# Later gathers, contexts four steps at a time, and running sums from two f32r halves in a one-layer language-model tower

**Profiler page.** How to read it: one execution, slowest core, us unless ns; L and a number is a source line. 1 busy time by engine, 2 the same in 40 slices (tenths; PEclk the granted TensorE clock), 3 DMA queues, 4 the chain that set the end, 5 groups by cost and what they waited for, 6 DMA issues and landing times.

```text
span 782.9 us, 21108 instructions
## 1 busy us (share of the span) xinstructions
PE 724.3 (93%) x7047; PEld 648.5 (83%) x7047; DVE 579.6 (74%) x1307; ACT 582.7 (74%) x1643; POOL 130.9 (17%) x205
## 2 busy tenths in 40 slices
PE   1378999999999999999999999999999999999964
PEld 0267888889989898889989898999989898999753
DVE  3345688777777887787777887777777887877763
ACT  2177888788888888788888887787888887787710
POOL 7210111111011111111111111111111111100010
PEclk9989999999999999999999999999999999999987
DMA  5231222332333222332333222333233222322000
GB/s 136 94 95 61 89 82 83 96 108 97 100 103 107 85 73 84 107 104 97 94 107 107 78 77 87 107 102 99 94 107 107 71 80 90 107 95 95 15 13 28
DMA packets 56015, 69.67 MB, mean 89 GB/s; under 512 B 6768, under 2 KB 41648, under 8 KB 55984
## 3 DMA queue, kind: packets, MB, share of 16 engines
q1 hardware_dynamic: 52048, 60.48, 22.6%
q0 software_dynamic: 3072, 8.39, 5.4%
q10 hardware_dynamic: 864, 0.40, 0.3%
HBM read 10.52 MB, written 8.39 MB: 24 GB/s over the span
## 4 chain that ended last, share of the span: by engine, by line
PE 77%; issue 12%; DVE 3%; DMA 3%; ACT 2%; SPq 2%; POOL 1%; ACTq 0%; POOLq 0%; DVEq 0%
PE ps_g L624 41%; PE ps_t L696 12%; PE ps_c L624 8%; PE ps_s L624 7%; PE ps_g L673 6%; PE ps_g L722 3%; SPq L234 1%; DMA q_stack<-q_low 1%; DMA gb_row<-in_gate_b 1%; ACT probs L338 1%; DMA raw<-in_woT 0%; SPq L239 0%; POOL rs L286 0%; DVE raw L452 0%; DVE xTl L494 0%
## 5 line engine op out<-in xcount | busy, mean ns | idle before, releaser
L338 ACT ACTIVATE probs<-ps_s,neg_max 128x128 f32<-128x128 f32 x1024 | 295.4, 386 | 80.6 <-DVE neg_max L486 80.6
L486 DVE TENSOR_REDUCE neg_max<-ps_s 128x4 f32<-128x512 f32 x256 | 176.3, 689 | 139.8 <-PE ps_s L624 137.1
L347 ACT COPY probsT<-ps_t 128x512 f32<-128x512 f32 x256 | 153.2, 599 | 50.0 <-PE ps_t L696 49.2
L696 PE MATMUL ps_t<-ident,probs 128*128 128x128 f32 x1024 | 154.8, 274 | 5.0 <-ACT probsT L347 4.9
L624 PE MATMUL ps_s<-k_stack,q_stack 128*128 128x256 f32 x512 | 124.3, 325 | 7.9 <-DMA q_stack<-q_low 7.9
L696 PEld LDWEIGHTS ps_t<-ident,probs 128*128 128x128 f32 x1024 | 119.7, 142 | 6.8 <-ACT probs L338 3.4
L286 POOL TENSOR_TENSOR rs<-ve,neg_half 128x2 f32<-128x2 f32 x32 | 22.1, 691 | 443.2 <-DVE ve L513 443.2
L624 PEld LDWEIGHTS ps_s<-k_stack,q_stack 128*128 128x128 f32 x512 | 78.2, 193 | 8.8 <-DMA q_stack<-q_low 8.8
L624 PE MATMUL ps_c<-probsT,v_aug 128*32 128x128 f32 x2048 | 83.1, 280 | 0.3 <-ACT probsT L347 0.3
L277 POOL DMA_INDIRECT x_emb<-in_emb,id_col x64 | 65.3, 1020 | 37.5 <-PE ps_g L673 21.7
L624 PEld LDWEIGHTS ps_c<-probsT,v_aug 128*32 128x32 f32 x2048 | 48.3, 109 | 17.9 <-ACT probsT L347 0.6
(11 more groups left out here) (120 smaller groups left out, 1783.9 us busy)
## 6 DMA issues: line engine op xcount, KB each, us to landing
k_stack<-k_high SPq DMA_DIRECT2D x128, 128.0 KB, 2.4
q_stack<-q_high SPq DMA_DIRECT2D x64, 256.0 KB, 2.5
k_stack<-k_low SPq DMA_DIRECT2D x64, 128.0 KB, 2.3
q_stack<-q_low SPq DMA_DIRECT2D x32, 256.0 KB, 2.5
out<-y SPq DMA_DIRECT2D x32, 256.0 KB, 2.1
x_emb<-in_emb,id_col POOLq DMA_INDIRECT x64, 3.6
raw<-in_wkT SPq DMA_DIRECT2D x1, 256.0 KB, 3.2
raw<-in_wqT SPq DMA_DIRECT2D x1, 256.0 KB, 4.6
```

What stands on the lines that cost most here:

```text
L338: last = nc.scalar.activation(probs[s % 2][:, j], ps_s[s % 2][:, j * SEQ:j * SEQ + SEQ], ACT.Exp, bias=neg_max[s % 2][:, j:j + 1])
L347: nc.scalar.copy(probsT[st % 4][:], ps_t[:]).then_inc(act_pT, 1)
L486: nc.vector.tensor_reduce(neg_max[s % 2][:], ps_s[s % 2][:].rearrange("p (h k) -> p h k", h=HPS), axis=AX.X, op=ALU.max, negate=True).then ...
L696: last = nc.tensor.transpose(ps_t[:, j * SEQ:j * SEQ + SEQ], probs[st % 2][:, j], ident[:])
```

**Timings so far.**

- median of three runs: 786.07 us (785.45 to 786.98)
- profiled execution: 785.01 us, its span 782.9 us
- TensorE matmuls busy: 724.3 us, 93% of the span
- VectorE busy: 579.6 us, 74%
- ScalarE busy: 582.7 us, 74%
- GpSimd busy: 130.9 us, 17%
- granted TensorE clock, mean over the run: 0.98
- one steady turn (transposes of step 5 at 400.71 and 422.76 us): 22.05 us

**Task.**

```python
h = emb[x]                                            # tokens
q, k, v = split(h @ Wq.T + bq), split(h @ Wk.T + bk), split(h @ Wv.T + bv)
attn = softmax(einsum('bhqd,bhkd->bhqk', q, k) / sqrt(16))
h = merge(einsum('bhqk,bhkd->bhqd', attn, v)) @ Wo.T + bo
n = layernorm(h)
Bu = (n @ B_w.T) @ C_w.T
s = exclusive_scan(a=sigmoid(log_decay), b=Bu)        # sum over earlier tokens i of decay**i * Bu[i]
h = h + sigmoid(n @ gate_w.T + gate_b) * s
h = h + layernorm(h) @ sign(weight).T
```

**Modification.** Three parts. On GpSimd the gathers of pair t+2 are issued behind the second layer norm's power instead of between the two powers, and the id copies behind the first. The contexts of four steps are made in one visit, at steps 2 and 6, instead of two steps at steps 0, 2, 4 and 6; there are eight buffers of turned probabilities in place of four. GpSimd rounds `state_in` to f32r and subtracts to get the low half, and the running sums are two f32r matmuls, one for each half, with the 0/1 matrix `earlier` as f32r too.

```diff
@@ -77,7 +77,8 @@
         powers = sb("powers", [P, C, SEQ])
 
         powers_tok = sb("powers_tok", [P, D])
-        earlier = sb("earlier", [P, SEQ])
+        earlier_raw, earlier = sb("earlier_raw", [P, SEQ]), sb("earlier", [P, SEQ], f32r)
+        ones_col = sb("ones_col", [P, 2])
 
         gb_row, gb_high, gb_parts = sb("gb_row", [P, D]), sb("gb_high", [P, D], f32r), sb("gb_parts", [P, D], f32r)
         one_of_each = sb("one_of_each", [P, SEQ], f32r)
@@ -103,7 +104,7 @@
         v_aug = [sb(f"v_aug{p}", [P, 2, HEADS, VW]) for p in range(2)]
         neg_max = [sb(f"neg_max{p}", [P, HPS]) for p in range(2)]
         probs = [sb(f"probs{p}", [P, HPS, SEQ]) for p in range(2)]
-        probsT = [sb(f"probsT{p}", [P, HPS, SEQ]) for p in range(4)]
+        probsT = [sb(f"probsT{p}", [P, HPS, SEQ]) for p in range(8)]
         ctx_raw = [sb(f"ctx_raw{b}", [P, 4, SEQ]) for b in range(2)]
         inv_sum = sb("inv_sum", [P, 2, HEADS])
         ctx_tok = sb("ctx_tok", [P, 2, D])
@@ -116,6 +117,7 @@
         xn1, xn2 = sb("xn1", [P, 2, D]), sb("xn2", [P, 2, D])
         gate_tanh = sb("gate_tanh", [P, 2, D])
         state_in = sb("state_in", [P, 2, D])
+        state_high, state_low = (sb(f"state_{n}", [P, 2, D], f32r) for n in ("high", "low"))
         gated = sb("gated", [P, 2, D])
         y = [sb(f"y{p}", [P, 2, D]) for p in range(2)]
 
@@ -165,6 +167,7 @@
         dve_ctxlo = sem("dve_ctxlo")
         dve_klo, dve_qlo, dve_xlo, dve_xn1lo, dve_xn2lo = (sem("dve_klo"), sem("dve_qlo"), sem("dve_xlo"),
                                                            sem("dve_xn1lo"), sem("dve_xn2lo"))
+        state_highs, state_lows = sem("state_highs"), sem("state_lows")
         dve_in, dve_gated, dve_y = sem("dve_in"), sem("dve_gated"), sem("dve_y")
 
         block = ctx.enter_context(nc.Block())
@@ -251,11 +254,14 @@
             nc.gpsimd.affine_select(out=ident[:], in_=ident[:], compare_op=ALU.not_equal, fill=1.0, base=0,
                                     pattern=[[-1, P]], channel_multiplier=1).then_inc(const_ready, 1)
             nc.gpsimd.memset(neg_half[:], -0.5).then_inc(const_step, 1)
-            nc.gpsimd.memset(earlier[:], 1.0).then_inc(bias_made, 1)
+            nc.gpsimd.memset(earlier_raw[:], 1.0).then_inc(bias_made, 1)
             pool.wait_ge(bias_made, 1)
-            nc.gpsimd.affine_select(out=earlier[:], in_=earlier[:], compare_op=ALU.is_ge, fill=0.0, base=-1,
+            nc.gpsimd.affine_select(out=earlier_raw[:], in_=earlier_raw[:], compare_op=ALU.is_ge, fill=0.0, base=-1,
                                     pattern=[[1, SEQ]], channel_multiplier=-1).then_inc(bias_made, 1)
-            pool.wait_ge(const_step, 2)
+            pool.wait_ge(bias_made, 2)
+            nc.gpsimd.tensor_copy(earlier[:], earlier_raw[:]).then_inc(bias_made, 1)
+            nc.gpsimd.memset(ones_col[:], 1.0).then_inc(const_step, 1)
+            pool.wait_ge(const_step, 3)
             pool.wait_ge(ids_ready, 1)
 
             def copy_ids(pair, par):
@@ -279,16 +285,25 @@
                         bass.IndirectOffsetOnAxis(ap=id_col[par][b][:], axis=0)).then_inc(gathered[par][b], 16)
 
             def turn(t, par):
-                copy_ids(t + 2, par)
+                if exists(t - 3):
+
+                    await_event(pool, dve_in, 1, t - 3, 1)
+                    await_event(pool, pe_sums, 1, t - 4, 1)
+                    nc.gpsimd.tensor_tensor(state_high[:], state_in[:], ones_col[:].unsqueeze(2).to_broadcast([P, 2, D]),
+                                            ALU.mult).then_inc(state_highs, 1)
+                    await_event(pool, state_highs, 1, t - 3, 1)
+                    nc.gpsimd.tensor_tensor(state_low[:], state_in[:], state_high[:].bitcast(fp32),
+                                            ALU.subtract).then_inc(state_lows, 1)
                 if exists(t - 2):
                     await_event(pool, dve_ve1, 1, t - 2, 1)
                     await_event(pool, dve_xn1, 2, t - 3, 2)
                     nc.gpsimd.tensor_tensor(rs1[:], ve1[:], neg_half[:], ALU.pow).then_inc(rs1_done, 1)
-                gather(t + 2, par)
+                copy_ids(t + 2, par)
                 if exists(t - 3):
                     await_event(pool, dve_ve2, 1, t - 3, 1)
                     await_event(pool, dve_xn2, 2, t - 4, 2)
                     nc.gpsimd.tensor_tensor(rs2[:], ve2[:], neg_half[:], ALU.pow).then_inc(rs2_done, 1)
+                gather(t + 2, par)
                 if isinstance(t, int) and t < 0:
                     nc.gpsimd.memset(k_stack[par][:].bitcast(fp32), 0.0).then_inc(zeroed, 1)
                     nc.gpsimd.memset(q_stack[par][:].bitcast(fp32), 0.0).then_inc(zeroed, 1)
@@ -343,12 +358,8 @@
                     pair, st = before(t, s, 2)
                     if exists(pair):
                         await_event(act, pe_pT, STEPS, pair, st + 1)
-                        await_event(act, pe_pv, STEPS, *after_four(pair, st))
-                        nc.scalar.copy(probsT[st % 4][:], ps_t[:]).then_inc(act_pT, 1)
-
-                def after_four(pair, st):
-                    p4, s4 = before(pair, st, 4)
-                    return p4, s4 + 1
+                        await_event(act, pe_pv, STEPS, pair - 1, st + 1)
+                        nc.scalar.copy(probsT[st][:], ps_t[:]).then_inc(act_pT, 1)
 
                 def move_ctx(pair, b):
                     if exists(pair):
@@ -609,7 +620,7 @@
                 maxima(7)
                 if exists(t - 2):
                     await_event(dve, pe_state, 1, t - 2, 1)
-                    await_event(dve, pe_sums, 1, t - 3, 1)
+                    await_event(dve, state_lows, 1, t - 3, 1)
                     nc.vector.tensor_tensor(state_in[:], g0[:].rearrange("p (b d) -> p b d", b=2),
                                             powers_tok[:].unsqueeze(1).to_broadcast([P, 2, D]),
                                             ALU.mult).then_inc(dve_in, 1)
@@ -638,7 +649,7 @@
                 last = nc.tensor.transpose(ps_t[:, c * P:c * P + P], powers[:, c], ident[:])
             last.then_inc(powers_turned, 1)
             pe.wait_ge(powers_made, 3)
-            pe.wait_ge(bias_made, 2)
+            pe.wait_ge(bias_made, 3)
             pe.wait_ge(bias_step, 4)
             pe.wait_ge(act_prep, 3)
 
@@ -698,7 +709,7 @@
 
                 def context(s):
 
-                    for back in (4, 3):
+                    for back in (6, 5, 4, 3):
                         pair, st = before(t, s, back)
                         if not exists(pair):
                             continue
@@ -712,7 +723,7 @@
                             await_event(pe, act_ctx, 2, pair, 1)
                         for j in range(HPS):
                             last = mm(ps_c[VW * j:VW * j + VW, g * SEQ:g * SEQ + SEQ],
-                                      v_aug[vp][:, b, g * HPS + j], probsT[st % 4][:, j])
+                                      v_aug[vp][:, b, g * HPS + j], probsT[st][:, j])
                         last.then_inc(pe_pv, 1)
 
                 def context_rows(b, dst):
@@ -732,7 +743,7 @@
                 def attention(s):
                     turn_probs(s)
                     scores(s)
-                    if s % 2 == 0:
+                    if s in (2, 6):
                         context(s)
 
 
@@ -752,8 +763,9 @@
 
                 attention(2)
                 if exists(t - 3):
-                    await_event(pe, dve_in, 1, t - 3, 1)
-                    mm(g3[:], earlier[:], state_in[:].rearrange("p b d -> p (b d)")).then_inc(pe_sums, 1)
+                    await_event(pe, state_lows, 1, t - 3, 1)
+                    mm(g3[:], earlier[:], state_high[:].rearrange("p b d -> p (b d)"), True, False)
+                    mm(g3[:], earlier[:], state_low[:].rearrange("p b d -> p (b d)"), False, True).then_inc(pe_sums, 1)
                 if exists(t + 1):
                     for b in range(2):
                         await_dma(pe, gathered[1 - par][b], t + 1, 1 - par)
```

**Estimate beforehand.** Besides the matmul queue, two chains over ScalarE and VectorE were taken to bind almost as tightly. Per turn -0.65 + 0.45 + 0 + 0.45 = +0.25 us, 8 us over some 31 turns: 793 us, range 779 to 802.

**Effect.** New time over old: 1.0126, so slower.

The kernel takes 796.12 us (median of ten runs, 792.95 to 798.58) against 785.90 us before (782.41 to 786.98): ratio 1.0126, 95% interval 1.0104 to 1.0147, so 1.3% slower. The profiled execution took 795.47 us.

A forecast was written before the change was run, and what follows sets the result against it.

The forecast's parts named there:

- Step 0: Taking the visit to the contexts out of this step brings the scores of step 2 forward by about 0.65 us.
- Step 2: The longer visit here delays ScalarE's copy of ctx_raw, and through it the key projection, by 0.45 us.
- Step 4: The visit taken out gains nothing: VectorE waits for the scores, then works without a pause up to k_low.
- Step 6: The longer visit to the contexts here adds its 0.45 us to the turn in full.
- Running sums: On TensorE, two f32r matmuls take 0.6 us instead of 0.96, but lie off the path over ScalarE.
- Gathers: Issued later on GpSimd, they still have a turn to land.
- The sum: All terms together make a turn 0.25 us longer, 8 us over some 31 turns.
- The rival: Chains shrink with the matmul queue; half of the 0.96 us a turn is kept, 771 us; chance of faster 0.25.

**Why the prediction was right.**

The forecast was 793 us with a range of 779 to 802; 796.12 us was measured. In a visit TensorE makes the contexts of several attention steps in one go, and the change makes two visits of four steps a turn, at steps 2 and 6, out of four visits of two. The main cause of the loss is the visit taken out of step 4: it gave back nothing (3.64 us from the scores of step 4 to the gate's projection, against 3.63 with the visit), while its contexts made the visit at step 6 0.44 us longer; what the visit taken out of step 0 gave, 0.60 us, was mostly used up by the longer one at step 2, 0.44 us. With the contexts changed alone the kernel took 795.89 us, with everything 796.12.

- **Step 0, predicted 0.65 us earlier.** Taking the visit out of step 0 brought the scores of step 2 forward by 0.60 us (from 7.02 to 6.42 us behind the scores of step 7). Right.
- **Step 2, predicted 0.45 us later.** The contexts, 32 records in the trace, last 1.01 us instead of 0.57. ScalarE copies the context bank only when all are in, and behind that copy stand the exponentials, the copy to xT, VectorE's subtraction (xTl) and the key projection, which came 0.44 us later behind the scores (4.51 against 4.07); its weight load waited 0.61 us for xTl, 0.22 before. With only the contexts of steps 4 to 7 merged, where just these two terms act, the kernel was faster, 781.10 us.
- **Step 4, predicted to gain nothing.** From the scores to the gate's projection it took 3.63 us with the visit and 3.64 without. VectorE starts at those scores and works through to k_low (the low half of the keys), whose input must be read from the bank that the gate's projection overwrites. That this wait is the cause was shown by shortening VectorE's chain: with three small instructions moved behind k_low, and TensorE's work untouched, the stretch fell to 3.27 us and the turn by 0.36 us, some 10 us in all at like clocks (the medians are 795.89 and 781.43 us).
- **Step 6, predicted 0.45 us later in full.** Measured 0.44 (3.75 against 3.31). With only the contexts of steps 0 to 3 merged, where just this and step 4 act, the kernel took 798.92 us.
- **Running sums, predicted off the path.** The two f32r matmuls take 0.57 us instead of 0.96 (predicted 0.6), and with the sums changed alone the kernel took 787.29 us against 785.60: the 0.39 us saved was lost in front of the key projection, which waited for xTl. Behind the longer visit the shorter sums brought the key projection 0.07 us forward (4.51 us against 4.58 with the contexts alone), so they are not wholly off the path. GpSimd was done with the halves at 415.90 us, 3.5 us before the sums began. Its subtraction took 1.28 us where VectorE's of the same size takes 0.69. The Trainium skill (GPSIMD Engine Reference, section 3.1, Elementwise) gives an f32 addition of two tensors on GpSimd 1.96 times VectorE's time. These two numbers, 1.86 to one, about agree.
- **Gathers, predicted to have a turn to land.** From issue to the transposes of that pair it is about 15 us rather than a turn of 22 (404.78 to 420.02 us). The landing takes 4.0 us, so it sufficed.

The sum was predicted as +0.25 us a turn and 8 us in all. The terms give -0.60 + 0.44 + 0.01 + 0.44 = +0.29 us, and over some 31 turns 9 us of the 10.2 measured; the term most off in size is step 0, 0.05 us too large. About 1 us more stands in one turn of 23.13 us, in which a score waited 0.9 us for the copy of the queries.

The rival was that TensorE's queue of matmuls alone sets the time and that half of the 0.96 us cut from it a turn would be kept, 771 us. It fell: matmuls were busy 15.1 us less (709.2 against 724.3) in a span that was 10.5 us longer. The Trainium skill (Perfetto Trace Analysis, Identifying the Most-Contended Engine) says to optimise the engine with the highest occupancy first, but warns that TensorE's matmul busy share is no good measure of how close a kernel is to its roofline. Here TensorE led before the change by its matmuls (93%) and by its weight loads (83%), with VectorE and ScalarE at 74% each, and less matmul work still went with a slower kernel. The warning itself is tested by no run here.

**What to carry to other kernels.**

An engine that is busy nearly all the time can still be one of several chains of about the same length; before work is cut from it, look, for each place where it is cut, at what the next instruction with a foreign input waits for, and at how far that input's end lies ahead of its start (here 0.06 us for k_low). Merging small visits into large ones saves the fixed part, but it delays whoever waits for the last of them; so price both, place by place: here 0.62 us gained against 0.52 lost with only the contexts of steps 4 to 7 merged, and nothing gained against 0.44 lost with only those of steps 0 to 3. When a cut comes back as a wait, shorten the chain that ends the wait: moving three small instructions of VectorE gave back 0.36 us a turn.

**What the runs showed of the hardware that was not expected.**

With the gathers moved, other transfers took longer to land. Issued behind the second layer norm's power, the gathers run beside the copies into the stacked queries and keys, and the median time from issue to landing of `q_stack<-q_low` went from 2.5 to 3.7 us. The issues of the kernel after (KB each, then the median microseconds to landing):

```profile
k_stack<-k_low SPq DMA_DIRECT2D x64, 128.0 KB, 3.7
q_stack<-q_low SPq DMA_DIRECT2D x32, 256.0 KB, 3.7
...
x_emb<-in_emb,id_col POOLq DMA_INDIRECT x64, 4.0
```

With the contexts changed alone and with the running sums changed alone, and the gathers where they were, `q_stack<-q_low` landed in 2.5 us both times. That leaves the moved gathers as the cause; no run has them alone. The slack before the scores took nearly all of it: in the 18 turns from 200 to 600 us only one score waited for that copy, 0.9 us, and the whole change is not measurably slower than its contexts alone.
